# Attention layers of a graph network: another order within the step, carry rows by DMA, and roots by logarithm and exponential

## The edit

In both attention layers:

- Only row 127 of carry_to was ever other than zero. The unpacking now computes that row for all edges and stores it in DRAM (carried_key_rows); SyncE loads 2 KB of it per step into the tile, which is cleared once. VectorE's four carry_to instructions per step are gone, in the edge pass of the convolution as well.
- The square root and the reciprocal behind it become Ln and Exp with a scale of -0.5 on ScalarE, and one table set that has both is loaded before the steps. The maximum with 1e-12 becomes a Relu with a bias ahead of the Ln.
- The order within a step changes: on TensorE the transposes of the normalised rows come first and those of the source rows after the aggregation; on VectorE the denominators come first, n2T right after qk, the key matrices and cT after the clip, and the weights of the finished rows (rw) last; on ScalarE the exponential stands after the first hand-over of the carry, and rT after the fourth.

```diff
+            for l in range(2):
+                before = t["SORTED"][l * LIST + P - 1:l * LIST + P - 1 + EP, :].rearrange("(t c) k -> t c k", c=P)
+                sp.dma_start(lastT[1:HT, l, 0, :], before[0:HT - 1, 0, :]).then_inc(loaded, 16)
+                sp.dma_start(lastT[:, l, 1, :], before[HT - 1:NT - 1, 0, :]).then_inc(loaded, 16)
             sp.wait_ge(floats, 2)
...
+            sp.wait_ge(from_ready, 1)
+            for l in range(2):
+                sp.dma_start(t["FROMROW"][l].rearrange("(a r c) -> r a c", a=2, c=P), fromT[:, l, :, :]).then_inc(stored, 16)
+            sp.wait_ge(stored, 64)
...
+            dve.wait_ge(last_ready, 2)
+            dve.wait_ge(floats, 2)
+            for l in range(2):
+                for a in range(2):
+                    o = dve.tensor_scalar(fromT[:, l, a, :], listT[:, 0, l, a, :], lastF[:, l, a:a + 1], None, ALU.is_equal)
+            o.then_inc(from_ready, 1)
...
+                    pace(sp, sp_passed, agg_mm, (s - 1) * ET)
+                    sp.dma_start(cm[P - 1:P, m % 2, :, :], t["FROMROW"][0, bass.ds(s * (ET * P), ET * P)].rearrange("(o j c) -> o j c", o=1, c=P)
+                                 ).then_inc(from_loaded[m % 2], 16)
+
+            sp.wait_ge(cm_cleared, 1)
             run_steps(sp, step, EG, LO, HI, UN)
 
...
-                if not isinstance(s, int) or E <= s < EG + (H if last else E):
-                    n = s - E
-                    need(dve, std_ready, n + 1)
-                    need(dve, n_ready, s - F)
-                    if last:
-                        need(dve, r_ready, s - K)
-                    dve.reciprocal(rstd[:, before, :, :], std[:, before, :, :]).then_inc(rstd_ready, 1)
-                    need(dve, rstd_ready, n + 1)
-                    dve.scalar_tensor_tensor(out=nb[:, before, :, :], in0=mv[:, before, :, :, 0], scalar=-1.0,
-                                             in1=rstd[:, before, :, :], op0=ALU.mult, op1=ALU.mult).then_inc(nb_ready, 1)
...
+                if last:
+
+                    g, mg = s - F, m - F
+                    if exists(g):
+                        need(dve, n2_turned, g + 1)
+                        need(dve, x2_mm, g)
+                        dve.tensor_copy(n2T[:, :, :], ps_r[:, :, :]).then_inc(n2T_ready, 1)
+
+                if exists(ga):
+                    need(dve, qk_ready, ga + 1)
+                    need(dve, exp_ready, ga - 1)
+                    dve.tensor_reduce(att[:, a2, :], qk[:, :, :].rearrange("p j (h d) -> p (j h) d", h=HEADS),
+                                      AX_X, ALU.add).then_inc(att_ready, 1)
+                    need(dve, att_ready, ga + 1)
+                    dve.tensor_scalar(att[:, a2, :], att[:, a2, :], -10.0, 10.0, ALU.max, ALU.min).then_inc(clip_ready, 1)
+
+                if not isinstance(s, int) or E <= s < EG + (H if last else E):
+                    n = s - E
+                    need(dve, rstd_ready, n + 1)
+                    need(dve, n_ready, s - F)
+                    if last:
+                        need(dve, r_ready, s - K)
+                    dve.scalar_tensor_tensor(out=nb[:, before, 0:kinds, :], in0=mv[:, before, 0:kinds, :, 0], scalar=-1.0,
+                                             in1=rstd[:, (m - 1) % 4, 0:kinds, :], op0=ALU.mult, op1=ALU.mult).then_inc(nb_ready, 1)
+
+                if exists(ga):
+                    dve.tensor_copy(kc[:, a2, :], c["ek"][:, 0, 0, bass.ds(ga * ET, ET)]).then_inc(kc_ready, 1)
+                    need(dve, kc_ready, ga + 1)
+                    dve.wait_ge(keys_loaded[a2], dma_count(ga, a2, 2))
+                    need(dve, agg_mm, (ga - 1) * ET)
+                    for j in range(ET):
+                        o = dve.tensor_scalar(S[:, a2, j, :], keys[:, a2, j * P:(j + 1) * P], kc[:, a2, j:j + 1], None, ALU.is_equal)
+                    o.then_inc(S_ready, 1)
+
                 g, mg = s - B, m - B
...
-                    dve.tensor_reduce(att[:, a2, :], qk[:, :, :].rearrange("p j (h d) -> p (j h) d", h=HEADS),
-                                      AX_X, ALU.add).then_inc(att_ready, 1)
-                    need(dve, att_ready, ga + 1)
-                    dve.tensor_scalar(att[:, a2, :], att[:, a2, :], -10.0, 10.0, ALU.max, ALU.min).then_inc(clip_ready, 1)
-
-                    lo = 1 if isinstance(ga, int) and ga == 0 else 0
-                    if lo:
-                        dve.memset(kc[:, a2, 0:1], -1.0)
-                    dve.tensor_copy(kc[:, a2, lo:], c["ek"][:, 0, 0, bass.ds(ga * ET - 1 + lo, ET + 1 - lo)]).then_inc(kc_ready, 1)
-                    need(dve, kc_ready, ga + 1)
-                    dve.wait_ge(keys_loaded[a2], dma_count(ga, a2, 2))
-                    need(dve, agg_mm, (ga - 1) * ET)
-                    for j in range(ET):
-                        kj = keys[:, a2, j * P:(j + 1) * P]
-                        dve.tensor_scalar(S[:, a2, j, :], kj, kc[:, a2, j + 1:j + 2], None, ALU.is_equal)
-                        o = dve.tensor_scalar(cm[QUAD:, a2, j, :], kj[QUAD:, :], kc[QUAD:, a2, j:j + 1],
-                                              c["e127"][QUAD:, :], ALU.is_equal, ALU.mult)
-                    o.then_inc(S_ready, 1)
...
-                        need(dve, n2_turned, g + 1)
-                        need(dve, x2_mm, g)
-                        dve.tensor_copy(n2T[:, :, :], ps_r[:, :, :]).then_inc(n2T_ready, 1)
-
                 if exists(gd):
...
 
-                    g, mg = s - K, m - K
-                    if exists(g):
-                        p2, sl = mg % 2, m % 2
-                        row = x2[:, mg % 4, :, :]
-                        need(dve, nrm_ready, g + 1)
-                        dve.tensor_scalar(nrm[:, p2, :], nrm[:, p2, :], EPS_L2, None, ALU.max).then_inc(nmax_ready, 1)
-                        need(dve, nmax_ready, g + 1)
-                        dve.reciprocal(inv[:, p2, :], nrm[:, p2, :]).then_inc(inv_ready, 1)
-                        need(dve, inv_ready, g + 1)
...
                         tail.then_inc(mv_ready, 1)
 
+                    g, mg = s - K, m - K
+                    if exists(g):
+                        p2, sl = mg % 2, m % 2
+                        row = x2[:, mg % 4, :, :]
+                        need(dve, inv_ready, g + 1)
+                        dve.tensor_tensor(w1[:, p2, :], inv[:, p2, :], c["fin"][:, 0, bass.ds(g * ET, ET)], ALU.mult)
+                        dve.tensor_tensor(row[:, :, W], rstd[:, (m - 2) % 4, 1, :], inv[:, p2, :], ALU.mult)
+                        dve.tensor_copy(row[:, :, W + 4], dv[:, mg % 8, :])
+                        dve.tensor_tensor(row[:, :, W + 1], nb[:, sl, 1, :], inv[:, p2, :], ALU.mult).then_inc(k_ready, 1)
...
-                if exists(g):
-                    need(act, r_turned, g + 1)
-                    need(act, q_mm, g)
-                    nc.scalar.copy(rT[:, :, :], ps_r[:, :, :]).then_inc(rT_ready, 1)
                 hand_on(0)
-                hand_on(1)
                 g, mg = s - A, m - A
                 if exists(g):
                     p2 = mg % 2
...
                                          ACT.Exp).then_inc(exp_ready, 1)
+                hand_on(1)
                 hand_on(2)
                 hand_on(3)
+                g, mg = s - B, m - B
+                if exists(g):
+                    need(act, r_turned, g + 1)
+                    need(act, q_mm, g)
+                    nc.scalar.copy(rT[:, :, :], ps_r[:, :, :]).then_inc(rT_ready, 1)
...
                         o = nc.scalar.activation(nrmd[:, p2, j, :], emb[:, p2, j, :], ACT.Identity,
-                                                 bias=nb[:, before, 0, j:j + 1], scale=rstd[:, before, 0, j:j + 1])
...
                         need(act, ss_ready, g + 1)
-                        need(act, inv_ready, g - 1)
-                        nc.scalar.activation(nrm[:, p2, :], ss[:, p2, :], ACT.Sqrt).then_inc(nrm_ready, 1)
+                        nc.scalar.activation(over[:, :], ss[:, p2, :], ACT.Relu, bias=c["eps"][:, 2:3]).then_inc(nmax_ready, 1)
+                        need(act, nmax_ready, g + 1)
+                        nc.scalar.activation(nrm[:, p2, :], over[:, :], ACT.Ln, bias=c["eps"][:, 3:4]).then_inc(nrm_ready, 1)
+                        need(act, nrm_ready, g + 1)
+                        need(act, rw_ready, g - 1)
+                        nc.scalar.activation(inv[:, p2, :], nrm[:, p2, :], ACT.Exp, scale=-0.5).then_inc(inv_ready, 1)
                 n = s - D_
...
-                    need(act, rstd_ready, n - 1)
-                    nc.scalar.activation(std[:, par, 0, :], mv[:, par, 0, :, 1], ACT.Sqrt, bias=c["eps"][:, 1:2])
-                    nc.scalar.activation(std[:, par, 1, :], mv[:, par, 1, :, 1], ACT.Sqrt,
-                                         bias=c["eps"][:, 0:1]).then_inc(std_ready, 1)
-
+                    o = nc.scalar.activation(std[:, par, 0, :], mv[:, par, 0, :, 1], ACT.Ln, bias=c["eps"][:, 1:2])
+                    if last:
```

(102 more changed lines are left out.)

16 lines of the change are left out of this document (removed).

## The computation

```python
def gt_layer(edge_index, embeds, qT, kT, vT, ln_s, ln_b):
    rowE, colE = embeds[rows], embeds[cols]
    q, k, v = heads(rowE @ qT), heads(colE @ kT), heads(colE @ vT)
    expAtt = exp(clip(einsum('ehd,ehd->eh', q, k), -10, 10))
    att = expAtt / (segment_sum(expAtt, rows)[rows] + 1e-08)
    out = segment_sum(att[..., None] * v, rows) + embeds
    return layernorm(out, eps=1e-6) * ln_s + ln_b

h = relu(layernorm(x));  e = h @ W_P_w + W_P_b + W_pos
e = gt_layer(edges, e, q1, k1, v1, ...);  e = gt_layer(edges, e, q2, k2, v2, ...)
x = x + e @ inv_w + inv_b
h = relu(layernorm(x));  H = h / max(norm(h), 1e-12)
z = gcn(edges, H @ W_gcn) + b_gcn + 0.1 / n * (H @ (H.T @ H) @ W_V)
return x + l2_normalize_rows(relu(z))
```

## Baseline

| | |
|---|---|
| time, median of 3 | 5077.81 us |
| profiled execution: time, span | 5071.82 us, 5070.1 us |
| PE busy | 3950.2 us, 78% |
| VectorE (DVE) busy | 3723.9 us, 73% |
| ScalarE (ACT) busy | 2798.4 us, 55% |
| GpSimd (POOL) busy | 2683.5 us, 53% |
| mean granted TensorE clock | 0.835 |

### Profiler output for the unedited kernel

One profiled execution on the slowest core, in us unless ns is written; L12 is line 12 of the kernel. 1 busy time (PEld: TensorE's weight loads), 2 busy tenths in 40 slices (PEclk: granted clock), 3 DMA queues, 4 the chain that ended last, 5 costly groups with the idle time before them and its releaser, 6 DMA issues. The chain is left out here.

```text
span 5070.1 us, 81958 instructions
## 1 busy us (share of the span) xinstructions
PE 3950.2 (78%) x17865; PEld 3048.2 (60%) x17865; DVE 3723.9 (73%) x13592; ACT 2798.4 (55%) x7488; POOL 2683.5 (53%) x3830
## 2 busy tenths in 40 slices
PE   7886477777777677777748888788789997998897
PEld 2464366666666555555526666666667774766665
DVE  7996599999999565555537776776679995766665
ACT  0253477777777444333325554555479994545444
POOL 0177455555555577777755555665310006777776
PEclk9998799999999766555557776886799997988988
DMA  1132677777777433333323222332146663333332
GB/s 29 34 96 71 146 239 232 234 233 227 232 230 237 129 113 112 112 112 112 112 82 93 85 85 78 88 86 80 46 164 217 216 214 119 91 97 100 101 103 76
DMA packets 486495, 666.73 MB, mean 132 GB/s; under 512 B 89971, under 2 KB 348437, under 8 KB 486266
## 3 DMA queue, kind: packets, MB, share of 16 engines
q1 hardware_dynamic: 392186, 435.25, 28.0%
q0 software_dynamic: 94080, 229.20, 15.6%
HBM read 330.39 MB, written 355.85 MB: 135 GB/s over the span
## 5 line engine op out<-in xcount | busy, mean ns | idle before, releaser
L1291 POOL DMA_INDIRECT dst_rows<-embed,gather_idx x392 | 394.3, 1006 | 187.0 <-issue 106.8
L1291 POOL DMA_INDIRECT src_rows<-embed,gather_idx x392 | 384.6, 981 | 119.4 <-issue 119.4
L1096 PE MATMUL ps_x<-w2c,e1T 128*128 128x256 f32 (+1 forms) x782 | 219.9, 421 | 252.9 <-DVE x L930 252.5
L1498 ACT COPY carry<-ps_a 32x136 f32<-32x136 f32 x392 | 103.5, 264 | 548.5 <-PE ps_a L1589 541.4
L1059 PE MATMUL ps_hth<-r,rw 128*128 128x256 f32 x1564 | 372.4, 389 | 0.6 <-ACT rw L992 0.6
L1306 POOL DMA_INDIRECT x_rows<-x_new,final_idx x196 | 196.2, 1001 | 325.2 <-DVE x_new L1459 277.2
L1797 PE MATMUL n_ps_z<-n_wsum,n_hT 128*128 128x256 f32 x1564 | 359.2, 379 | 0.3 <-DVE n_hT L1718 0.3
L1587 PE MATMUL ps_a<-vals,same_src 128*128 128x136 f32 x784 | 251.5, 417 | 129.7 <-DVE avg L1367 68.5
L1059 PEld LDWEIGHTS ps_hth<-r,rw 128*128 128x128 f32 x1564 | 308.9, 198 | 47.5 <-ACT rw L992 1.4
L1096 PEld LDWEIGHTS ps_x<-w2c,e1T 128*128 128x128 f32 (+1 forms) x782 | 149.3, 205 | 296.0 <-issue 274.5
L1628 PE MATMUL ps_kv<-qkv,cT 128*128 128x256 f32 x784 | 268.5, 504 | 71.7 <-DVE x_new L1472 63.5
(11 more groups left out here) (254 smaller groups left out, 12598.5 us busy)
## 6 DMA issues: line engine op xcount, KB each, us to landing
embed<-xt SPq DMA_DIRECT2D x260, 396.0 KB, 4.3
embed<-e SPq DMA_DIRECT2D x260, 198.0 KB, 4.5
x_rows<-x SPq DMA_DIRECT2D x130, 396.0 KB, 4.5
n_x_in<-x_rows SPq DMA_DIRECT2D x130, 396.0 KB, 3.3
xt<-in_x_dram SPq DMA_DIRECT2D x130, 384.0 KB, 3.7
out_dram<-n_o_sb SPq DMA_DIRECT2D x130, 384.0 KB, 2.3
keys<-sorted_key_rows SPq DMA_DIRECT2D x98, 256.0 KB, 3.4
krow<-key_rows SPq DMA_DIRECT2D x49, 256.0 KB, 3.2
```

The lines of the kernel that those rows point to most:

```text
L1096: o = pe.matmul(ps_x[0:p, j, :], e1T[:, mg % 2, j, 0:p], c["w2c"][:, :], start=True, stop=True)
L1291: pool.indirect_dma_start(tile[:, slot, j, :], None, source[:, :], bass.IndirectOffsetOnAxis(idx[:, islot, kind, j:j + 1], 0)).then_inc(lo ...
L1498: nc.scalar.copy(carry[QUAD:, j, :], ps_a[QUAD:, j, 0:VW]).then_inc(carry_ready, 1)
```

## On the chip

Change in run time: +0.82%.

The changed kernel takes 5141.03 us (median of 14 runs, 5118.91 to 5160.41), the kernel before 5099.32 us on the same chips: ratio 1.0082, with a 95% interval of 1.0063 to 1.0101. It is slower by 0.8%. The profiled executions took 5071.82 us before and 5137.22 us after: 65 us apart, where the medians are 42 us apart, because that execution of the kernel before was one of its shortest (its runs go from 5069.49 to 5118.99 us).

The account below looks back on a forecast made before the run. Layer 2 was to be bound by GpSimd's issuing, or TensorE at a low clock, at 17.7 us per step: 49 steps x 3.5 us = 172 us less, 7 us more in unpacking, giving 4,913 us, range 4,855 to 4,990.

Parts of the forecast that it names:

- the limit of 17.7 us per step in layer 2: Layer 2 attention: a step falls from about 21.2 us to 17.7, so 49 steps x 3.5 us = 172 us less.
- about 13.5 us of VectorE work: Layer 2: the work VectorE keeps per step after the change, below the next limit.
- 16.1 to 17.9 us of GpSimd issuing: GpSimd's issuing per step as next limit: 16.1 us from layer 2 without its wait, 17.9 us from layer 1.
- TensorE at a low clock as the other limit: Layer 2: TensorE named as alternative next limit when its clock is low, with no size given.
- VectorE's wait for them: Layer 2: VectorE's 157.1 us wait for the transposes behind n2T, 4.2 us per step, should mostly go.
- the mechanism of the forecast: Layer 2: with VectorE's waits and work cut, GpSimd stops waiting 5.1 us per step for x_new; its issuing limits.
- The savings: Layer 2, per step: carry_to off VectorE, 1.6 us; two table loads off ScalarE, together 2.5 us; additions under 1 us.
- The convolution: Graph-convolution layer: no gain expected, because its last chain is GpSimd too.
- Layer 1, forecast at no gain: Layer 1 attention: no gain, as GpSimd's 17.9 us per step is nearly all its own issuing.
- The unpacking: Unpacking: 7 us more, because it now waits for two further rounds of small transfers.
- The way to the other side that was named: Both layers: aggregation may wait for VectorE's clip, 1 us more in 98 steps, 5,175 us; chance of slower 0.03.

## Review

### Why the prediction was wrong

**The main cause.** The forecast was 4,913 us; the changed kernel took 5141.03 us, against 5099.32 us before. The change is slower because its new order on VectorE puts the block of the finished rows and their weights (rw) between the x2 sum (the layer's output rows) and avg, the division of the aggregated sums, for which TensorE waits. TensorE stands idle for about 2.5 us (88.6 us / 35) ahead of the aggregation in each step of layer 2, where it was 1.6 us in 28 of some 38 steps before, and its granted clock fell to half at 34 of these 35 waits, against 21 of 28 before. The mean clock of layer 2 fell from 0.76 to 0.67, a step grew from 20.4 to 22.1 us, and layer 2 took 80 us more in the two traced executions. Shown by filling that wait: with 20 useless transposes per step in it the clock was 0.99 and the kernel took 4905.21 us; with the same 20 at a place where TensorE does not wait it took 5185.45 us. With that block alone put back ahead of the x2 sum it took 4856.78 us.

**The step that failed: the limit of 17.7 us per step in layer 2.** The forecast took VectorE's and GpSimd's waits off, found about 13.5 us of VectorE work (12.5 in the changed kernel, 428.66 us in 800) and 16.1 to 17.9 us of GpSimd issuing, and named TensorE at a low clock as the other limit without giving it a price. TensorE was the limit (VectorE waited 340.3 us in 800 for its x2 product), and the clock was the term left out. Four of the matmuls for H.T @ H take 1.13 us at the full clock and 2.08 at half. Counted as the forecast counted, by gathers of dst rows in 800 us, a step went from 21.2 us not to 17.7 but to 23.4 us (137 gathers). That there was no room could have been read beforehand: TensorE was busy for 665 of 800 us at a mean clock of 0.76, which is 17.6 us in each step of 21.2 us, so a step of 17.7 us needed a higher clock or a TensorE without any wait.

**The order was read from one side.** The forecast saw that the transposes for n2T (the turned normalised rows) came first and that VectorE's wait for them (157.1 us in 800) would go. It went, to 0.0. It did not ask what VectorE now does between the x2 sum and avg: the block of the finished rows and rw, 1.84 us (3021.09 to 3022.93). With that block alone put back ahead of the x2 sum, where VectorE is idle for 7.7 us, the kernel took 4856.78 us. That run also bears out the mechanism of the forecast: with the clock up for most of the time (0.88), GpSimd waits for almost nothing but its own issuing (0.9 us for VectorE in 700 us), and by the count of gathers a step takes 17.5 us, next to the 17.7 taken.

**What was right.** The savings are real, but small by themselves: with carry rows by SyncE and Ln and Exp in the old order, the kernel took 5032.23 us, 1.3% less than before. The convolution did not move (3 us from the end of layer 2 to the end). Layer 1, forecast at no gain, gained 18.3 us in the two traced executions (layer 2 opened at 2601.7 us instead of 2620.0; in the four other runs with the new order in layer 1 it opened at 2594.9 to 2600.6). With the old order put back it opened at 2614.4 us; whether that gain of 5.6 us is one cannot be said, as the traces with the new order differ by 6.8 us among themselves. The unpacking was forecast to take 7 us more; its last instruction starts at 1715.0 us instead of 1714.7.

**The way to the other side that was named** was ScalarE's exponential between two hand-overs of the carry, at 5,175 us, with TensorE's aggregation waiting for VectorE's clip. The aggregation did come to wait for VectorE in every step, but for avg: in 800 us of layer 2 TensorE's list of waits after the change has no row for the carry, and ScalarE's exponential waited 5.9 us for the clip. That the time came near 5,175 us is chance.

### What to carry to other kernels

When TensorE is near its limit in a stage, look at where its waits stand and not only at their sum: this change cut the sum from 134.0 to 108.1 us in 800 and still lost, because the wait ahead of the aggregation grew from 1.6 to 2.5 us and the clock of the matmuls behind it was halved in nearly every step. Before moving work on another engine, find the instruction that TensorE waits for next and put nothing ahead of it that could run in that engine's own idle time. A cheap test for such a loss is useless TensorE work put in the wait, and the same work where there is no wait as the control: here the first took 236 us off and the second put 44 us on.

### What was not expected of the hardware

Useless work made the kernel faster: 20 transposes more per step, 4905.21 us instead of 5141.03. It cannot be read off one wait's length whether the clock falls. In the filled run TensorE waited 1.46 and 1.68 us for gathered rows in two steps, and the clock stayed at 1.00 through both; in the kernel before, waits of 1.40 us for avg at 3059.22 and 3083.07 us were each followed within some 2 us by the lower clock. The two differ in what comes next (24 transposes there, the aggregation here) and in the waits shortly before. What comes next does not decide it alone: 7 of the 28 waits for avg before were not followed by a fall, among them the one of 1.52 us up to 3017.14 us, behind which the clock stayed at 1.00 to 3,036 us. How long the clock stays down goes with the place: some 10 to 20 us at the waits for avg, ahead of the aggregation, and some 3 to 7 us at those for x_new, ahead of the k and v matmuls, in the kernel before. Neither was tried by a run of its own.

A table load cost ScalarE no more than itself. In the timeline of the kernel before, nothing stands between the instruction ahead of it, the load and the square root:

```profile
3009.26 0.18 ACT L1544 ACTIVATION_READ_ACCUMULATOR rsq<-r 128x1 f32 x1
3009.46 1.28 ACT L1548 ACT_TABLE_LOAD   x1
...
3010.76 0.20 ACT L1548 ACTIVATE nrm<-ss 128x4 f32<-128x4 f32 x1
```

From 3009.44 to 3010.76 us are 1.3 us; the loads at 2203.49 and 3020.10 us stand the same way. The Trainium skill ("ScalarE: Activation LUTs", section "What ACT_TABLE_LOAD costs") has about 1.28 us for the load, which agrees, and a drain of about 1.38 us more per switch, which this trace does not show; the measurement decides.
